# Experts of a token in order of number, and a wait for each second-pass tile in place of one at the seam

### What does this kernel compute?

```python
logits = flat @ router_w.T
probs = softmax(logits)
topk_probs, topk_idx = top_k(probs, 2)
topk_probs = topk_probs / (sum(topk_probs) + 1e-09)
gates = einsum('nk,nke->ne', topk_probs, one_hot(topk_idx, 8))
h = silu(flat @ w1[e].T) * (flat @ w3[e].T)        # for every expert e, 341 wide
out = einsum('ne,nec->nc', gates, h @ w2[e].T)
```

### What does the change do?

Each token's two chosen experts are put in order of number: the first pass takes the lower, the second the higher, and the two weights follow. Expert 7 is then never in the first pass nor expert 0 in the second, so a pass has 70 tiles. For each tile of the second pass the table now also holds how many scatters must have landed: those of the first-pass tiles of all experts lower than the tile's own. SyncE loads that number with the row numbers and waits for it, on four semaphores, ahead of each second-pass tile; the wait for the whole first pass at its first tile is gone.

```diff
-    NT = N // TW + NE - 1
+    NT = N // TW + NE - 2
...
-        PICK_STEPS = 10
+        PICK_STEPS = 14
...
                 held["at"] = lead - st.par
+                if not st.bounded and st.which == 1 or st.bounded and st.g() + st.left() > NT:
+                    if st.bounded:
+                        sp.wait_ge(table_ready, 2)
+                    _, held["first"] = nc.values_load_multi_w_load_instructions(
+                        first_done[0:1, bass.ds(st.g(), st.left())], engines=[mybir.EngineType.SP], min_val=16, max_val=16 * (NT + 1))
+
+            def first_of(st):
+
+                return held["first"][st.par % TU]
...
-                if st.bounded and st.g() == NT:
-                    sp.wait_ge(fill_landed[1], (NE + 1) * 16)
-                    for lane in range(SL):
-                        sp.wait_ge(out_scattered[lane], scattered_before(NT, lane))
                 if st.has(0):
                     l, q, k = st.lane(0, TL), st.lane(0, TT), int(st.second(0))
                     after_apart(sp, h13_ps, (st.g(-TT) + 1) * EC)
+                    if k:
+                        for lane in range(SL):
+                            after_apart(sp, out_scattered[lane], first_of(st))
...
                     after_apart(dve, pick_step, indices)
+                    for k, op in enumerate((ALU.min, ALU.max)):
+                        ins = dve.tensor_tensor(ordered[:, :, k], topi[:, :, 0], topi[:, :, 1], op)
+                    sorted_choices = mark(ins)
+                    for k, op in enumerate((ALU.is_lt, ALU.is_gt, ALU.is_lt)):
+                        ins = dve.tensor_tensor(sides[:, :, k], topi[:, :, 0], topi[:, :, 1], op)
+                    sided = mark(ins)
+                    after_apart(dve, pick_step, sorted_choices)
                     for k in range(TOPK):
                         ins = dve.tensor_tensor(picks[p][:, :, k, :], enum[:, :].unsqueeze(1).to_broadcast([P, GB, NE]),
-                                                topi[:, :, k:k + 1].to_broadcast([P, GB, NE]), ALU.is_equal)
+                                                ordered[:, :, k:k + 1].to_broadcast([P, GB, NE]), ALU.is_equal)
                     ins.then_inc(picks_ready, 1)
...
                     summed = mark(dve.tensor_reduce(lsum, lexp, AX.X, ALU.add))
+                    after_apart(dve, pick_step, sided)
+                    for k in range(TOPK):
+                        ins = dve.scalar_tensor_tensor(out=shares[:, :, k, :], in0=lexp[:, :, 0:TOPK], scalar=1.0 / WS, in1=sides[:, :, k:k + TOPK],
+                                                       op0=ALU.mult, op1=ALU.mult)
+                    shared = mark(ins)
...
+                    after_apart(dve, pick_step, shared)
+                    weighed = mark(dve.tensor_reduce(weight, shares, AX.X, ALU.add))
...
-                    after_apart(dve, pick_step, inverted)
+                    after_apart(dve, pick_step, weighed)
                     for k, at in enumerate((G1, G2)):
-                        ins = dve.scalar_tensor_tensor(out=r[:, :, at], in0=lexp[:, :, k], scalar=1.0 / WS, in1=dinv, op0=ALU.mult, op1=ALU.mult)
+                        ins = dve.tensor_tensor(r[:, :, at], weight[:, :, k], dinv, ALU.mult)
...
+            tstep(dve.tensor_tensor(needed, past[:, 1, :], tiles[:, 0, :], ALU.mult))
+            tstep(dve.tensor_reduce(tile_needs, needed, AX.X, ALU.add))
+            dve.tensor_scalar(tile_needs, tile_needs, 1.0, None, ALU.add).then_inc(tile_cols_ready, 1)
             tstep(dve.memset(exp_row, 0.0))
+            tstep(dve.memset(first_done[:, :], 16.0))
...
+            dve.wait_ge(tile_cols_ps, 2)
+            tstep(dve.tensor_copy(first_done[:, NT:TOPK * NT], bank[6][0:1, 0:NT]))
+            dve.tensor_scalar(first_done[:, NT:TOPK * NT], first_done[:, NT:TOPK * NT], 1, 4, ALU.logical_shift_right, ALU.logical_shift_left).then_inc(table_ready, 1)
...
+            pe.wait_ge(tile_cols_ready, 2)
+
+            pe.transpose(bank[6][0:1, 0:P], tile_needs, ident[:, :]).then_inc(tile_cols_ps, 1)
```

More of the change, by code:

```diff
@@ L149, in build @@
         tile_row = sb("tile_row", [1, TOPK, P], I32)
+        first_done = sb("first_done", [1, TOPK * NT], I32)
         EBITS = 3
@@ L278, in build @@
         negmax = carve(GB)
+        ordered, weight = [carve(GB * TOPK).rearrange("p (b k) -> p b k", k=TOPK) for _ in range(2)]
+        sides = carve(GB * (TOPK + 1)).rearrange("p (b k) -> p b k", k=TOPK + 1)
+        shares = carve(GB * TOPK * TOPK).rearrange("p (b k j) -> p b k j", b=GB, k=TOPK)
         CLASSES = TOPK * NE
@@ L294, in build @@
         tiles_le = carve(CLASSES * NE).rearrange("p (k a e) -> p k a e", k=TOPK, e=NE)
+        needed = carve(NE)
+        tile_needs = carve(1)
         past, pastn = [by_class() for _ in range(2)]
```

### Where does the old version spend its time?

The page is one execution under the profiler, slowest core; times in us unless marked ns, Lnnn a source line. Parts: engine busy times, 40 slices in busy tenths (PEclk is TensorE's granted clock), DMA queues, the critical chain, the costliest instruction groups (busy, mean ns, idle before and its releaser), DMA issues.

```text
span 1216.4 us, 37113 instructions
## 1 busy us (share of the span) xinstructions
PE 1078.6 (89%) x9558; PEld 811.1 (67%) x9559; DVE 922.3 (76%) x3404; ACT 758.5 (62%) x1784; POOL 698.4 (57%) x761
## 2 busy tenths in 40 slices
PE   3899999899999899999999469999999489999994
PEld 2677777665955455555555338888888478888884
DVE  4688888668637788888888627888888378888884
ACT  2688778677436767776777516666666256666662
POOL 4155555402614788888888824566666436666664
PEclk9899999999999999999999669999999799999998
DMA  6966666543675788778773159887889245554552
GB/s 174 244 201 212 216 205 200 188 124 79 200 222 167 191 198 198 196 200 192 201 196 97 66 151 227 207 219 201 209 217 209 90 107 133 126 128 111 132 135 54
DMA packets 288539, 207.55 MB, mean 171 GB/s; under 512 B 149959, under 2 KB 265138, under 8 KB 288466
## 3 DMA queue, kind: packets, MB, share of 16 engines
q1 hardware_dynamic: 270962, 161.52, 52.4%
q0 software_dynamic: 17504, 45.13, 11.6%
HBM read 94.56 MB, written 88.67 MB: 151 GB/s over the span
## 4 chain that ended last, share of the span: by engine, by line
PE 50%; issue 13%; DVE 11%; DMA 10%; POOL 8%; SPq 5%; ACT 2%; DVEq 0%; POOLq 0%; ACTq 0%
PE bank L1628 6%; DMA routed<-work,spare 6%; PE bank L1630 6%; PE bank L1629 6%; PE bank L1643 3%; PE bank L1642 3%; PE bank L1644 3%; POOL routed L846 3%; PE bank L1450 3%; DVE spare L1045 2%; PE bank L1418 2%; POOL out_dram L881 2%; SPq L730 2%; PE bank L1437 2%; PE bank L1411 2%
## 5 line engine op out<-in xcount | busy, mean ns | idle before, releaser
L1004 ACT ACTIVATE slots<-bank 128x256 f32<-128x256 f32 x426 | 163.3, 383 | 205.2 <-PE bank L1630 195.2
L1628 PE MATMUL bank<-slots,spectral 128*128 128x256 f16 x852 | 235.6, 277 | 32.0 <-DMA slots<-joined 15.9
L1324 DVE SCALAR_TENSOR_TENSOR slots<-bank,slots 128x256 f32<-128x256 f32 x426 | 178.7, 419 | 110.6 <-ACT slots L1004 101.2
L1629 PE MATMUL bank<-slots,spectral 128*128 128x256 f16 x852 | 234.6, 275 | 0.0
L1630 PE MATMUL bank<-slots,work 128*128 128x256 f16 x852 | 234.4, 275 | 0.0
L881 POOL DMA_INDIRECT joined<-work,slots x142 | 141.0, 993 | 112.1 <-issue 61.0
L881 POOL DMA_INDIRECT out_dram<-work,slots x142 | 140.7, 991 | 105.9 <-issue 57.7
L1009 ACT ACTIVATE slots<-slots 128x256 f16<-128x256 f32 x426 | 174.2, 409 | 5.8 <-DVE slots L1324 5.8
L1330 DVE TENSOR_TENSOR slots<-slots 128x256 f16<-128x256 f32 x426 | 176.6, 414 | 0.0
L1642 PE MATMUL bank<-spectral,slots 128*128 x852 | 152.3, 219 | 7.0 <-DVE slots L1330 3.9
L846 POOL DMA_INDIRECT routed<-work,spare x128 | 134.8, 1053 | 33.1 <-issue 30.6
(11 more groups left out here) (259 smaller groups left out, 2889.8 us busy)
## 6 DMA issues: line engine op xcount, KB each, us to landing
saved_states<-slots SPq DMA_DIRECT2D x32, 768.0 KB, 4.6
slots<-saved_states SPq DMA_DIRECT2D x32, 768.0 KB, 6.1
work<-routed SPq DMA_DIRECT2D x71, 260.0 KB
xring<-in_x_dram SPq DMA_DIRECT2D x64, 256.0 KB, 2.9
work<-joined SPq DMA_DIRECT2D x71, 130.0 KB
conv_spectrum<-xring SPq DMA_DIRECT2D x33, 256.0 KB, 2.3
work<-in_adj_dram SPq DMA_DIRECT2D x32, 256.0 KB, 3.6
work<-conv_spectrum SPq DMA_DIRECT2D x32, 256.0 KB
```

Source lines behind the costliest of these rows:

```text
L1004: act.activation(act1[c], h1_of(st, 0, c), ACT.Silu, scale=1.0 / WS).then_inc(act1_ready, 1)
L1324: dve.scalar_tensor_tensor(out=hid[c], in0=h3_of(st, off, c), scalar=1.0 / WS, in1=act1[c], op0=ALU.mult, op1=ALU.mult).then_inc(hid_ready, 1)
L1628: pe.matmul(o, hi[:, at], xh, start=True, stop=False)
L1629: pe.matmul(o, hi[:, at], xl, start=False, stop=False)
```

### What were the times without the change?

| what | value |
|---|---|
| time, median of 3 | 1221.67 us (1221.22 to 1226.06) |
| the profiled execution, its own time | 1218.28 us |
| its span | 1216.4 us |
| TensorE (PE) busy | 1078.6 us, 89% |
| VectorE (DVE) busy | 922.3 us, 76% |
| ScalarE (ACT) busy | 758.5 us, 62% |
| GpSimd (POOL) busy | 698.4 us, 57% |
| granted TensorE clock, mean | 0.963 |

### What was predicted before the run?

Routing loop, seam and second pass were to decide, with SyncE becoming the second pass's limit: 1221.7 - 19 (seam) - 6 (tiles) + 20 (ordering) + 1 (table) + 30 (SyncE) = 1248 us, range 1226 to 1275.

### What happened to the run time?

Change in run time: +0.56%.

| what | before | after |
|---|---|---|
| time, median of 12 runs each | 1222.66 us | 1229.56 us |
| range of the runs | 1219.14 to 1232.11 us | 1220.87 to 1238.92 us |
| ratio after to before | | 1.0056, 95% interval 1.003 to 1.0082 |
| span of the profiled execution | 1216.4 us | 1231.2 us |
| granted TensorE clock, mean | 0.963 | 0.961 |

The change makes the kernel slower by 0.56%, about 6.9 us. The two profiled executions lie 14.8 us apart in span, since the one of before (1218.28 us) is among the quick ones of its kernel and the one of after (1232.95 us) is above its median; sizes are therefore taken from the timed ratios, and the traces tell where the time lies.

What follows compares the result with a forecast made beforehand.

Steps and rivals of the forecast that it cites:

- The ordering costs 0.6 us a group, 20 us in all: Routing loop: five small VectorE operations ahead of the picks expose some 0.6 us in each of 32 groups, +20 us.
- a pair's 0.25 us: Routing loop: the time taken for a pair of small VectorE operations, of which a group gets about eight more.
- The step behind it: Routing loop: TensorE already waits for the picks (0.66 us), so operations ahead of them are exposed without slack.
- the three later operations: Routing loop: three of the added VectorE operations fit the 0.57 us that VectorE waits for ScalarE.
- SyncE becomes the limit of the second pass, +30 us: Second pass: register loads and waits add 3.8 to 9 us a block against about 1 us slack; +20 to +60.
- The seam gives 19 us: Between the passes: missing matmuls are worth 22 us; the pipeline's own drain, some 3 us, stays; -19 us.
- Two tiles less give 6 us: Both passes: one tile less in each, at 3.14 us for each tile, -6 us.
- The longer table costs 1 us: Tile table: being longer, it adds 1 us.
- The way to the other side: Second pass and routing loop: SyncE's slack hides its cost, ordering costs 0.3 us a group; near 1208 us; faster 0.10.

### Why was the prediction right in direction and wrong in size?

The main cause of the measured 0.56% is SyncE. For each second-pass tile it now waits on four semaphores, and for each block of eight tiles it loads eight more values into registers. Without these loads and waits, with waits for constants at two tiles in their place, the changed kernel took 1211.06 us, 0.9868 of before (0.9805 to 0.993), instead of 1.0056: they cost 0.0188, about 23 us. That is the whole of what the opened seam between the passes (about 12 us) and the two tiles fewer (9 us in the traces, 12 by the timed runs) had brought, and the ordering in the routing loop (about 7.5 us) then makes the kernel slower than before.

The forecast was 1248 us, 26 us slower than before; 6.9 us were measured. Each mechanism that it named was found in the traces; its sizes were off:

- *The ordering costs 0.6 us a group, 20 us in all.* This is the term that was most mis-sized. With the ordering alone the kernel was 1.0061 times as long (1.0031 to 1.0091), 7.5 us (4 to 11), and its median routing group 0.31 us longer. The forecast took a pair's 0.25 us from start to end as the price of two operations. But small VectorE operations overlap: in the trace after, the five take 0.39 us from the first one's start to the picks' start, and they put the picks off by 0.38 us. The Trainium skill says so too (VectorE: DVE Perf Modes, The DRAIN you can't avoid): a next operation that nothing holds back starts before the one ahead has drained; the trace agrees, with operations listed at about 0.16 us that start some 0.08 us apart. The step behind it held: TensorE was already waiting for the picks, and its wait in one group went from 0.66 to 0.96 us. That the three later operations fit in VectorE's wait for ScalarE held in the group looked at (0.57 us became 0.31).
- *SyncE becomes the limit of the second pass, +30 us.* Right in mechanism and inside the +20 to +60 given. A block of eight tiles went from 25.15 to about 28.7 us, the second pass is 24.3 us longer than with constant waits (234.53 against 210.27), and TensorE waited 21.4 us for loads where it had waited for none. With the loads alone put back, SyncE's gap between two blocks grew from 5.54 to 8.52 us: a loaded value cost 0.37 us, within the 0.27 to 0.54 taken (5.56 us over ten values gives 0.56 and not 0.54, which changes nothing). A wait cost about 0.07 us, near the low end of the 0.05 to 0.15 taken (2.67 against 2.41 us a tile, by four).
- *The seam gives 19 us.* It gave 12.4: at 70 tiles the time from the last tile of the first pass to the third of the second fell from 27.32 to 14.91 us. The wait for the first pass went as said, but the forecast lost at both ends. Before, the seam took 29.63 us, 20.2 more than three tiles of 3.14 us, and not 22; TensorE's waits that stay (the pipeline's own drain) are 5.4 us, not 3; and with two tiles fewer and the one wait kept the seam was already 2.4 us shorter, which is counted with the tiles.
- *Two tiles less give 6 us.* In the traces it was 9.1 us from the first tile to the end, and 12 by the timed runs; that the seam and the end shorten too was not foreseen, and why they do was not tried.
- *The longer table costs 1 us.* It can't be told from the spread of the routing loop; in the ratios it is part of what is put down to the seam.

The forecast errs by 19 us in all: 12.5 at the ordering, 7 at SyncE's loads and waits, 6 by the ratios at the tiles, less about 7 at the seam (-11.6 by the ratios, not -19), and 1 for the table. The way to the other side that the forecast named (SyncE's cost hidden in its slack, the ordering at 0.3 us a group, 1208 us) came true in its second half only.

Left open: the change and the four variants of it that were traced all have the ordering, and all five traces have some routing groups of 13 to 15 us, most of them at the same few places near the ends of the loop, where the one trace of before has 10 to 11 us; with the ordering alone the granted clock near the start of the loop was 0.89 instead of 1.00. At the last of these places VectorE stood still 2.7 to 2.9 us for nothing that the profile shows, where it had waited 0.53 us for ScalarE. This speaks for the ordering as their cause and not for chance, and the forecast had no term for it; what makes VectorE stand still was not tried. As the one trace of before is of a quick execution, the size is left to the timed runs: with all else that the ordering costs, 4 to 11 us.

### What carries over to other kernels?

An engine that only issues transfers has a budget like any other: add up its own time for a block (here about 24 of 25 us) before giving it a wait or a register load for each tile, since a wait for what has long happened still took 0.07 us here. A fine-grained dependency need be checked only at the few tiles where it can still be open; here waits at two tiles gave the seam's whole gain (14.91 us against 14.84 with waits at every tile), though at counts that suit these inputs. Cost small VectorE operations that depend on nothing just ahead by the distance between their starts (here 0.08 us), not by the length of each (0.16).

### What did the runs show of the hardware?

- Loading a value from an on-chip table into a SyncE register took 0.37 us, and a wait on a semaphore, against a register, for a count reached long ago about 0.07 us together with the semaphore increment that the kernel sets behind each. On register loads from HBM the Trainium skill (Runtime: NRT & Kernel Launch, Instruction fetch mechanics) gives about 200 ns each. No run here loads registers from HBM; those measured here, from the chip's own memory, took longer.
- With SyncE as the limit TensorE waited up to 3.6 us at a time in the second pass, and the clock granted in that stretch was 0.96, against 1.00 both before and with constant waits.
